# Eleven one-hot tables and sixty gathers in a recommendation tower: one table fewer by matmul, no gather held, more pauses

### Which function is being tuned?

```python
e = jnp.stack([tbl_0[ids[:, 0]], ..., tbl_25[ids[:, 25]]], axis=1)   # 512 x 26 x 128
sd = jnp.einsum('bfd,bd->bf', e, dense)
ss = jnp.einsum('bfd,bgd->bfg', e, e)
z = jnp.concatenate([dense, sd, ss[:, iu, ju]], axis=1)              # iu < ju: 325 pairs
h = jnp.concatenate([z, dense], axis=1)                              # 607 columns
h = jnp.maximum(h @ W_top1 + b_top1, 0.0)                            # 512
h = jnp.maximum(h @ W_top2 + b_top2, 0.0)                            # 256
y = h @ W_top3                                                       # 1
```

### What does the change do?

Table 2, the one with 10 chunks, leaves the one-hot list and is gathered. Eleven tables of 8 chunks each remain; what was T4 is now T3, and so on to T10. Each tile has 15 gathers, 60 in all, in batches of 4, 4, 4 and 3. No gather is held by dots any more. VectorE pauses in tables 2 to 9 (eight times) instead of in 4, 6 and 8. The steps are listed anew: batch B2.0 moves from before dots 0 to after it, and every later batch moves to about the next one's place. The banks of the batches change with that.

```diff
-ONEHOT_TABLES = [0, 3, 4, 2, 5, 7, 11, 15, 17, 18, 19, 21]
+ONEHOT_TABLES = [0, 3, 4, 5, 7, 11, 15, 17, 18, 19, 21]
-    HELD_BY_DOTS = {37: 1, 44: 2, 51: 3}
-    PAUSED_TABLES = (4, 6, 8)
+    HELD_BY_DOTS = {}
+    PAUSED_TABLES = range(2, 10)
-            T0 T1 B0.0 T2 T3 B0.1 T4 B0.2 T5 B0.3 T6 B1.0 T7 B1.1 T8 T9 B1.2 T10.0 B1.3 T11.0 B2.0 T10.1
-            D0 C0.0 T10.2 T10.3 T10.4 A10 T11.1 T11.2 T11.3 T11.4 C0.1 P0 B2.1 A11
-            D1 C1.0 B2.2 B2.3 L0.0 L0.1 R0.0 R0.1 C1.1 P1 B3.0 M0 H0
-            D2 Y0 C2.0 V0 B3.1 L1.0 L1.1 R1.0 R1.1 C2.1 P2 B3.2 M1 H1 B3.3 L2.0 R2.0
+            T0 T1 B0.0 T2 T3 B0.1 T4 B0.2 T5 B0.3 T6 B1.0 T7 B1.1 T8 B1.2 T9.0 B1.3 T10.0 T9.1
+            D0 C0.0 T9.2 T9.3 T9.4 A9 T10.1 T10.2 T10.3 T10.4 C0.1 P0 B2.0 A10
+            D1 C1.0 B2.1 B2.2 L0.0 L0.1 R0.0 R0.1 C1.1 P1 B2.3 M0 H0
+            D2 Y0 C2.0 V0 B3.0 L1.0 L1.1 R1.0 R1.1 C2.1 B3.1 P2 M1 H1 B3.2 B3.3 L2.0 R2.0
             D3 Y1 C3.0 V1 L2.1 R2.1 C3.1 P3 M2 H2
-        BATCHES_BEFORE_LATE = 9
-        BATCH_BANKS = "TLTLTLTLTTLTTTTD"
+        BATCHES_BEFORE_LATE = 8
+        BATCH_BANKS = "TLTLTLTLTLTTTTTD"
```

### What did one profiled run look like?

The page is one execution under the profiler, slowest core; times in us unless marked ns, Lnnn a source line. Parts: engine busy times, 40 slices in busy tenths (PEclk is TensorE's granted clock), DMA queues, the critical chain, the costliest instruction groups (busy, mean ns, idle before and its releaser), DMA issues.

```text
span 108.9 us, 2787 instructions
## 1 busy us (share of the span) xinstructions
PE 104.6 (96%) x1095; PEld 92.2 (85%) x1095; DVE 76.1 (70%) x204; ACT 66.0 (61%) x134; POOL 60.3 (55%) x62
## 2 busy tenths in 40 slices
PE   6999999999999999999999989999999999998992
PEld 6867888888888888888799979999989999898890
DVE  2099999999999999999950870699239830387102
ACT  5465559697998799989450992619133661385120
POOL 7877777877777777777700677777436600000000
PEclk9999999999999999999999999999999999999999
DMA  3889999393999999821100012222101210000000
GB/s 69 222 268 214 268 245 277 98 233 90 322 289 301 303 307 291 199 60 48 48 24 9 24 48 57 54 66 54 48 6 48 48 30 0 6 0 0 0 6 1
DMA packets 5057, 12.75 MB, mean 117 GB/s; under 512 B 1690, under 2 KB 1818, under 8 KB 5044
## 3 DMA queue, kind: packets, MB, share of 16 engines
q1 hardware_dynamic: 3204, 8.83, 29.0%
q0 software_dynamic: 1792, 3.67, 13.0%
q10 hardware_dynamic: 48, 0.07, 0.2%
HBM read 12.56 MB, written 0.00 MB: 115 GB/s over the span
## 4 chain that ended last, share of the span: by engine, by line
PE 42%; DVE 37%; DMA 8%; issue 6%; ACT 4%; SPq 1%; DVEq 0%
DVE onehot L394 18%; PE dots L540 14%; PE hidden L567 10%; DVE low L402 10%; DVE pairs L387 9%; DMA table<-tbl 8%; PE last_layers L464 3%; PE hidden L584 2%; PE last_layers L584 2%; PE turned L520 2%; PE turned L567 2%; PE hidden L556 2%; ACT high L330 2%; PE hidden L485 1%; PE last_layers L591 1%
## 5 line engine op out<-in xcount | busy, mean ns | idle before, releaser
L274 POOL DMA_INDIRECT rows<-tbl,gather_idx x56 | 57.4, 1025 | 25.8 <-issue 14.8
L394 DVE TENSOR_SCALAR onehot<-ids_h 125x512 fp32r<-125x512 f16 x98 | 35.8, 424 | 3.7 <-ACT ids_h L320 3.7
L387 DVE COPY pairs<-dots 31x128 f32<-31x128 f32 (+5 forms) x64 | 18.4, 287 | 18.3 <-PE dots L540 16.4
L314 ACT COPY pairs<-dots 31x128 f32<-31x128 f32 (+5 forms) x64 | 16.1, 251 | 14.9 <-PE dots L540 13.5
L485 PE MATMUL dots<-onehot,high 125*128 125x512 f32 (+1 forms) x66 | 25.0, 398 | 0.0
L485 PE MATMUL dots<-onehot,low 125*128 125x512 f32 (+1 forms) x66 | 23.8, 381 | 0.1
L330 ACT CAST high<-table 125x1024 fp32r<-125x1024 f32 (+2 forms) x13 | 13.0, 1002 | 8.7 <-DMA table<-tbl 8.6
L402 DVE TENSOR_TENSOR low<-table,high 125x512 fp32r<-125x512 f32 (+1 forms) x24 | 16.6, 690 | 0.1
L540 PE MATMUL dots<-embT 128*64 128x54 f32 x512 | 15.8, 223 | 0.4 <-DVE pairs L387 0.4
L540 PEld LDWEIGHTS dots<-embT 128*64 128x64 f32 x512 | 15.3, 138 | 1.0 <-issue 0.6
L485 PEld LDWEIGHTS dots<-onehot,low 125*128 125x128 f32 x66 | 12.3, 188 | 2.8 <-DVE low L402 0.7
(11 more groups left out here) (55 smaller groups left out, 107.7 us busy)
## 6 DMA issues: line engine op xcount, KB each, us to landing
table<-tbl SPq DMA_DIRECT2D x10, 448.0 KB
wp<-w_pairs SPq DMA_DIRECT2D x2, 512.0 KB, 5.7
rows<-tbl,gather_idx POOLq DMA_INDIRECT x56, 3.1
table<-tbl SPq DMA_DIRECT2D x1, 560.0 KB
table<-tbl SPq DMA_DIRECT2D x10, 52.0 KB
wd<-w_dense SPq DMA_DIRECT2D x1, 512.0 KB, 5.0
w2s<-w SPq DMA_DIRECT2D x1, 512.0 KB, 5.2
table<-tbl SPq DMA_DIRECT2D x2, 224.0 KB
```

What stands on the lines that cost most here:

```text
L274: pool.indirect_dma_start(out=rows[:, t % 2, n, :], out_offset=None, in_=tables[GATHERED_TABLES[n]][:, :], in_offset=bass.IndirectOffsetOn ...
L314: return nc.scalar.copy(dst, src)
L387: return nc.vector.tensor_copy(dst, src)
L394: nc.vector.tensor_scalar(onehot[i % STAGES][:, c, :], ids_h[:, i % ID_BUFFERS, :], float(c), None, ALU.is_equal).then_inc(onehot_ready, 1)
```

### How fast was the old version?

| | us |
|---|---|
| median of three runs | 110.77 |
| the profiled execution | 110.69 |
| its span, first to last instruction | 108.9 |
| TensorE busy | 104.6 (96%) |
| VectorE busy | 76.1 (70%) |
| ScalarE busy | 66.0 (61%) |
| GpSimd busy | 60.3 (55%) |

### What was expected?

VectorE was taken to end the table stage, and TensorE to bound nearly all after dots 1. Tables ending 4.40 us earlier, less 0.66 for transposes, gave -3.74 us: 107.0 us against the median of 110.77, range 106.3 to 108.5.

### Did it help?

New time over old: 0.9648, so faster.

The changed kernel takes **107.12 us** (median of ten runs) where the kernel before takes 111.29 in the same comparison: a ratio of **0.9648**, with an interval of 0.9612 to 0.9683. That is 3.9 us less by the ratio; the forecast was 3.74. One of the ten, 112.02 us at a mean granted clock of 0.984, counts as slow and is not in the ratio. The profiled execution took 106.62 us with a span of 104.8, 4.1 less than before.

What follows compares the result with a forecast made beforehand.

Steps and rivals of the forecast that it cites:

- Which engine ends the table stage: Table stage: VectorE, not TensorE, sets when the tables end, so its saving counts and they end 4.40 us earlier.
- the 1.6 us of room: TensorE late in the table stage: about 1.6 us to spare, so gather stalls at B1.2 and B1.3 cost nothing up to that.
- A pause costs 0.11 us: VectorE's tables: a paused table takes 4.06 us, an unpaused one 3.95; five added pauses cost 0.55 us.
- The rival of free pauses: VectorE's tables: pauses cost nothing and B2.0's place counts, giving 106.2 to 106.5 us; chance 0.10.
- The lock of three gathers to a table: Table stage: three gathers take as long as one table; every third starts about 0.53 us behind a second `low`.
- Holds costed at nothing: Gathers behind the tables: removing the waits for dots was counted as no gain or loss in itself.
- B2.0 at nothing: Before dots 0: moving this batch away gains nothing, as ScalarE's last table copy holds dots 0; otherwise up to 0.44 us.
- six transposes at 0.66: TensorE from dots 1 to dots 3: six more transposes at 0.11 us each give back 0.66 us.
- The cover of the last gather, 0.3 us: At B3.3: gather 59 lands at 84.1 and TensorE asks for it at 84.4, so in time by 0.3 us.
- the signs named for being right: In the profile: dots 0 near 51.3, dots 1 near 60.5, dots 3 near 86.7, no gather wait behind dots 1, tables 4.06 apart.

Runs made afterwards that it cites:

- run 9: Changed kernel without pauses, with a wait and a small memset on GpSimd ahead of its first gather: 105.85 us, ratio 0.9568.
- run 10: Changed kernel with its eight pauses, plus a wait and a small memset on GpSimd ahead of its first gather: 106.89 us, ratio 0.9609.
- run 7: Changed kernel with the pauses of the kernel before, in tables 4, 6 and 8 only: 107.17 us, ratio 0.9630.
- run 8: Changed kernel with one pause, in table 2: 106.94 us, ratio 0.9638.
- run 12: Changed kernel without pauses and with batch B2.1 moved from behind dots 1 to ahead of it: 107.20 us, ratio 0.9663.
- run 1: Changed kernel with all eight pauses taken out, the only edit: 107.09 us, ratio 0.9678.
- run 11: Repeat of the changed kernel without pauses and with a wait and small memset ahead of GpSimd's first gather: 106.31 us, ratio 0.9573.
- run 4: Kernel before with no gather held by dots, nothing else changed: 110.52 us, ratio 0.9977 (0.9943 to 1.0011).
- run 6: Changed kernel with the spreading matrix's tile twice as wide, all zeroed, so GpSimd's memsets take longer: 108.65 us, ratio 0.9790.
- run 2: Changed kernel with gathers 37, 44 and 51 held by dots 0, 1 and 2 again: 113.78 us, ratio 1.0266.
- run 3: Changed kernel with one hold, gather 37 waiting for dots 0: 109.34 us, ratio 0.9857.

### Why the prediction held, and where it did not

- **Which engine ends the table stage.** VectorE does: 32.40 us where 32.37 was expected, and where runs 9 and 10 differ in VectorE's pauses alone, dots 0 follows (50.32 and 51.42). The table was not taken out by itself, without the other edits; its share is read from these timelines. TensorE's 0.56 us wait at B1.2 fell into its spare time, as worked out. But the 1.6 us of room for such a wait was too much: 1.49 us (run 7, against run 8) moved dots 0 by 0.74, and 1.36 (run 12, against run 1) by 0.88, of which 0.12 came from its tables. Some 0.6 to 0.75 us are covered. The room had been counted on TensorE alone, and ScalarE's copy of B1.3 stands in between.
- **"A pause costs 0.11 us" is the step that failed as a rule.** It is true at the phase in which the kernel before and the changed one were profiled (runs 9 to 11), and so the sum came out. At the other phase a paused table still pays its pause, but an unpaused one loses 0.12 us in its one-hots instead (runs 1, 7, 8), so there it is worth nothing to take a pause out. I had taken a paused and an unpaused table of one profile as the two prices, without asking whether the gathers would keep their place. The rival of free pauses did not come about: in the profile after, a paused table takes 4.06 us and the unpaused one 3.95. With its eight pauses the changed kernel takes 4.06 us a table at either phase, so the forecast hung little on the phase that it fell into.
- **The lock of three gathers to a table** held in all profiles of eight-chunk tables. No wait for the semaphore that lets three gathers go per table shows in it: every gather of that stage starts 0.30 us behind the end of the one before, and their lengths, mostly 0.97 and 1.09 us, make up the pitch. The Trainium skill's rule in "SBUF — State Buffer", section "SBUF: two separate sides", is that VectorE and GpSimd exclude each other at a shared pair of ports when a VectorE instruction has two SBUF inputs and GpSimd's reads SBUF, or when VectorE's runs in a two-port mode. The trace agrees for the gather of 1.36 us beside the weight addition, 0.42 more than 0.94. The one-hots have one SBUF input and no profile shows their mode, so why three of them took 1.21 us at the phase 0.87 stays open; that the ports are the cause was not tried by itself.
- **Holds costed at nothing.** By their own they were worth about 0.4 us in the profiled executions, and by the ratio between nothing and 0.6 (run 4). The 0.36 us by which the profiled gain, 4.1, is above the sum, are mainly the start, 0.22, which I take for scatter (run 6), and so for luck, and an idle 0.17 us between dots 1 and B2.2 that is gone in the changed kernel and in run 4.
- **B2.0 at nothing; six transposes at 0.66.** Dots 0 waits for ScalarE's copy, as said. From dots 1 to dots 2 it is 11.51 us instead of 11.58, as that idle time went while a transpose was added, and from dots 2 to dots 3 14.48 instead of 13.85: +0.63, the five transposes and 0.1 of wait.
- **The cover of the last gather, 0.3 us, was none:** gather 59 starts 0.2 us earlier than worked out, but B3.3 is wanted 0.6 earlier, at 83.81, and waits 0.18: of the signs named for being right, this one, no wait for a gather behind dots 1, did not come. Runs 2 and 3 show how little was left: with the holds the whole gain is gone.

### What carries over to other kernels?

Where a stream of transfers issued by GpSimd runs beside a dense stretch of VectorE, look in the profile at which place of VectorE's pattern each transfer starts: if it stays the same table after table, the two are locked, and the price of a wait in either can depend on that place. Test such a price at every place that the profiles show before it enters a sum. Here the eight pauses that the change brought cost about 1 us at one place and nothing at the other. And when work is moved from one path to another, follow the other path to its last consumer: here sixty transfers at 1.25 us ended within 0.2 us of the moment they were needed, which also made holds that had been harmless cost six per cent.

### What was not expected of the hardware?

- The same unpaused tables ran in two steady phases, 3.95 and 4.06 us a table, kept for eight tables, in two kernels whose first gathers start 0.18 us apart (runs 1 and 9). The runs of one kernel lay at two levels 1.2 us apart (run 11); only the lower was profiled.
- A wait of 1.9 us of TensorE, between stretches in which it was busy throughout, was followed by a granted clock of 0.54 and cost 1.6 us more in the profiled execution; the three others of that kernel show no drop in their mean clock. Waits of 0.56, 1.36 and 1.49 us showed no such drop.
